# A graph attention stage: the order of its blocks, and how its matrix of edge counts is initialised

### Which function is being tuned?

```python
def _L0_gnn_ref(x, edge_index, W, att_src, att_dst, bias):   # N = 3125 nodes, H = 4 heads of C = 256
    xp = (x @ W).reshape(N, H, C)
    a_src = jnp.einsum('nhc,hc->nh', xp, att_src)
    a_dst = jnp.einsum('nhc,hc->nh', xp, att_dst)
    src = jnp.concatenate([edge_index[0], loops])            # 53125 edges, sorted by dst, and a loop for each node
    dst = jnp.concatenate([edge_index[1], loops])
    e = jax.nn.leaky_relu(a_src[src] + a_dst[dst], NEG_SLOPE)
    m = jax.ops.segment_max(e, dst, num_segments=N)
    ee = jnp.exp(e - m[dst])
    z = jax.ops.segment_sum(ee, dst, num_segments=N)
    alpha = ee / z[dst]
    out = jax.ops.segment_sum(xp[src] * alpha[:, :, None], dst, num_segments=N)
    return jax.nn.relu(out.reshape(N, H * C) + bias)
x = x + _L0_gnn_ref(_layernorm(x), edge_index, ...)
```

### What does the change do?

`RUNS` goes from three runs to seven shorter ones. Worked out from `visits_of`, the pairs before go 0 for 11 visits, 1 for 19, 0 for 14, 1 for 6: three changes of pair. After, they go 0 for 7, 1 for 12, 0 for 9, 1 for 7, 0 for 5, 1 for 4, 0 for 4, 1 for 2: seven changes.

The counts are initialised in one pass. In a matrix of 3125 columns stored flat, the diagonal cells are 3126 apart, so the whole store is 3125 rows of one followed by 3125 zeroes. GpSimd's indirect DMAs now wait for that pass instead of for the diagonal's. One row of zeroes for `x1` comes from the same tile.

```diff
-ZERO_PARTS = [5, 5, 5, 5, 5, 5, 4, 4]
-ZERO_AT = [0, 0, 1, 1, 2, 2]
+ROW = NODES + 1
+EYE_PARTS = [5, 4, 4, 4, 4, 4]
+EYE_AT = [0, 1, 2]
...
-RUNS = [11, 8, 6]
+RUNS = [7, 5, 4, 3, 2, 2, 2]
...
-                def clear(part):
-                    first = sum(ZERO_PARTS[:part])
-                    last = first + ZERO_PARTS[part]
-                    rows_dma(sp, cells[:, first * ZERO:last * ZERO].rearrange("p (a n) -> p a n", n=ZERO),
-                             zero[:, :].unsqueeze(1).broadcast_to([P, last - first, ZERO]), zeroed)
-
-                def clear_rest():
-                    rows_dma(sp, cells[:, whole * ZERO:whole * ZERO + rest], zero[:, 0:rest], zeroed)
-
-                def set_diagonal():
-                    sp.wait_ge(zeroed, (len(ZERO_PARTS) + 1) * ROWS_SEM)
-                    with nc.allow_non_contiguous_dma(reason="one cell of every row"):
-                        rows_dma(sp, diag, one[:, :].unsqueeze(2), diagonal)
+                def store_eye(part):
+                    first = sum(EYE_PARTS[:part])
+                    last = first + EYE_PARTS[part]
+                    rows_dma(sp, eyes[:, first:last, :], eye[:, :].unsqueeze(1).broadcast_to([P, last - first, ROW]), eye_out)
...
                     if t + 4 < NB:
                         load_x(t + 4)
-                    for part in range(2, len(ZERO_PARTS)):
-                        if ZERO_AT[part - 2] == t:
-                            clear(part)
-                    if t == ZERO_AT[-1]:
-                        clear_rest()
-                    if t == ZERO_AT[-1] + 2:
-                        set_diagonal()
+                    if t in EYE_AT:
+                        store_eye(3 + EYE_AT.index(t))
...
-                nc.vector.memset(zero[:, :], 0).then_inc(zero_made, 1)
-                nc.vector.memset(one[:, :], 1).then_inc(zero_made, 1)
+                nc.vector.memset(eye[:, :], 0).then_inc(eye_set, 1)
+                dve.wait_ge(eye_set, 1)
+                nc.vector.memset(eye[:, 0:1], 1).then_inc(eye_set, 1)
...
-                pool.wait_ge(diagonal, ROWS_SEM)
+                pool.wait_ge(eye_out, len(EYE_PARTS) * ROWS_SEM)
                 pool.sem_inc(issued, 1)
```

More of the change, by code:

```diff
@@ L609, in gat @@
         sb("beside", [P, 280], F32)
-        zero = sb("zero", [P, ZERO], U16)
+        eye = sb("eye", [P, ROW], U16)
         key_rm = sb("key_rm", [128, 4, P], F32)
@@ L627, in gat @@
         meet_i = sb("meet_i", [1, 1], F32)
-        one = sb("one", [P, NB], U16)
         pair = sb("pair", [2, P], F32R)
@@ L682, in gat @@
         xps = [xp0, xp1]
-        zero_made = own("zero_made")
-        zeroed = own("zeroed")
-        diagonal = own("diagonal")
+        eye_set = own("eye_set")
+        eye_out = own("eye_out")
         zero_out = own("zero_out")
@@ L764, in gat @@
         counts2 = counts[0:NODES * NODES, :].rearrange("(d s) o -> d (s o)", s=NODES)
-        cells = counts.rearrange("(p n) o -> p (n o)", p=P)
-        whole, rest = divmod(CELLS // P, ZERO)
-        diag = counts[:, :].rearrange("(p b s) o -> p b (s o)", b=NB, s=NODES + 1)[:, :, 0:1]
+        eyes = counts[:, :].rearrange("(p b s) o -> p b (s o)", b=NB, s=ROW)
         packed = FULL * 128 * P
@@ L850, in _ @@
                 store_ends(1, src_r)
-                sp.wait_ge(zero_made, 2)
-                clear(0)
                 sp.wait_ge(low_made, 2)
@@ L855, in _ @@
                     sp.dma_start(lows.rearrange("e (c r) -> r e c", c=4), low[:, :, :]).then_inc(low_stored, 16)
+                sp.wait_ge(eye_set, 2)
+                store_eye(0)
                 sp.wait_ge(low_stored, 16)
                 sp.dma_start(low_b[:, :, :], lows[:, 0:EG].partition_broadcast(NB)).then_inc(low_in, 16)
+                store_eye(1)
                 sp.wait_ge(w_lo_made, KC)
@@ L865, in _ @@
                 load_x(3)
-                clear(1)
-                sp.dma_start(x1[0:1, :], zero[0:1, :].bitcast(F32)).then_inc(zero_out, 16)
+                store_eye(2)
+                sp.dma_start(x1[0:1, :], eye[0:1, 2:2 + 2 * D].bitcast(F32)).then_inc(zero_out, 16)
                 for t in range(NB):
@@ L896, in load_counts @@
                         sp.wait_ge(zero_out, 16)
+                        sp.wait_ge(eye_out, len(EYE_PARTS) * ROWS_SEM)
                     if (1 - g, b) not in VISITS[:v]:
```

### What did one profiled run look like?

One profiled execution on the slowest core, in us unless ns is written; L12 is line 12 of the kernel. 1 busy time (PEld: TensorE's weight loads), 2 busy tenths in 40 slices (PEclk: granted clock), 3 DMA queues, 4 the chain that ended last, 5 costly groups with the idle time before them and its releaser, 6 DMA issues. The chain is left out here.

```text
span 4346.4 us, 52120 instructions
## 1 busy us (share of the span) xinstructions
PE 3897.4 (90%) x18567; PEld 3199.6 (74%) x18567; DVE 2581.9 (59%) x3763; ACT 1414.4 (33%) x1444; POOL 1534.9 (35%) x614
## 2 busy tenths in 40 slices
PE   6999595699999999994999996997997899898899
PEld 4667585588888888883888885885886677676687
DVE  6997774678888788884444442554443433333544
ACT  1111453466666666562121221001111222222100
POOL 0366798889998894001333330000000000000000
PEclk8999797899999999996999997998998899899899
DMA  8765622452224522514232224885223766754322
GB/s 256 94 69 60 113 30 25 73 108 49 49 49 81 97 50 50 131 34 125 76 90 80 90 81 134 240 237 166 76 85 90 133 110 123 127 107 94 110 87 71
DMA packets 497124, 429.03 MB, mean 99 GB/s; under 512 B 374285, under 2 KB 399712, under 8 KB 495941
## 3 DMA queue, kind: packets, MB, share of 16 engines
q1 hardware_dynamic: 320141, 425.56, 40.0%
q0 software_dynamic: 176800, 1.07, 4.4%
HBM read 303.04 MB, written 122.53 MB: 98 GB/s over the span
## 5 line engine op out<-in xcount | busy, mean ns | idle before, releaser
L1357 POOL DMA_INDIRECT counts<-gat_add,gat_cell x425 | 1277.4, 3006 | 399.0 <-issue 299.6
L1430 PE MATMUL gat_acc<-gat_xp,gat_flipped 125*125 125x257 f32 x5000 | 1232.4, 383 | 2.2 <-ACT gat_flipped L1016 1.3
L1430 PEld LDWEIGHTS gat_acc<-gat_xp,gat_flipped 125*125 125x125 f32 x5000 | 885.7, 190 | 107.8 <-ACT gat_flipped L1016 2.8
L1418 PEld LDWEIGHTS gat_turned<-ident,gat_wt 125*125 125x125 f32 x2500 | 401.9, 191 | 214.6 <-DVE gat_wt L1277 121.9
L1016 ACT ACTIVATE gat_flipped<-gat_turned 125x375 f32<-125x375 f32 (+1 forms) x800 | 371.9, 493 | 576.4 <-PE gat_turned L1418 576.3
L1418 PE MATMUL gat_turned<-ident,gat_wt 125*125 125x125 f32 x2500 | 408.8, 275 | 160.7 <-DVE gat_wt L1277 160.7
L1270 DVE SCALAR_TENSOR_TENSOR gat_wt<-gat_wt 125x3125 f32<-125x3125 f32 x100 | 341.4, 3414 | 107.0 <-ACT gat_wt L1004 107.0
L1859 PE MATMUL prop_acc<-prop_hh,prop_c_hi 125*125 125x512 f32 x1250 | 310.9, 405 | 65.8 <-ACT prop_hh L1799 56.3
L444 POOL TENSOR_TENSOR exp_x_rstd<-exp_x_var,exp_x_minus_half 125x1 f32<-125x1 f32 x25 | 13.5, 540 | 985.1 <-DVE exp_x_var L426 985.1
L1277 DVE TENSOR_TENSOR gat_wt<-gat_wt,gat_cnt 125x1625 f32<-125x1625 f32 x200 | 347.5, 1779 | 6.4 <-ACT gat_wt L1010 6.4
L1255 DVE CUSTOM_DVE_ANT_0 gat_wt<-gat_srow,gat_gone 125x3125 f32<-125x3125 f32 x100 | 341.1, 3411 | 7.8 <-DMA gat_srow<-score_rows 1.6
(11 more groups left out here) (209 smaller groups left out, 5760.8 us busy)
## 6 DMA issues: line engine op xcount, KB each, us to landing
gat_cnt<-counts SPq DMA_DIRECT2D x50, 683.6 KB
prop_cnt<-counts SPq DMA_DIRECT2D x50, 683.6 KB
val_cnt<-counts SPq DMA_DIRECT2D x25, 683.6 KB
counts<-gat_zero SPq DMA_DIRECT2D x6, 2240.0 KB
gat_x<-in_x SPq DMA_DIRECT2D x25, 448.0 KB
gat_xin<-in_x SPq DMA_DIRECT2D x50, 224.0 KB
x<-gat_x SPq DMA_DIRECT2D x50, 224.0 KB
mix_x<-x SPq DMA_DIRECT2D x25, 448.0 KB
```

What stands on the lines that cost most here:

```text
L1357: nc.gpsimd.indirect_dma_start(counts, bass.IndirectOffsetOnAxis(cell[:, q:q + 1], 0), add[:, q:q + 1], None, compute_op=ALU.add).then_inc ...
L1418: last = nc.tensor.transpose(turned[0:P, c % BUFS, b - START[c], 0:P], wt[:, u % 4, b * P:(b + 1) * P], ident[0:P, 0:P])
L1430: last = nc.tensor.matmul(acc[0:P, j, 0:C + 1], flipped[:, c % BUFS, b - START[c], :], xps[j][:, b, :], start=(b == 0), stop=(b == NB - 1))
```

### What were the times without the change?

| What | Before |
|---|---|
| time, median of 3 (lowest to highest) | 4359.88 us (4346.82 to 4360.58) |
| the profiled execution's own time | 4348.17 us |
| its span | 4346.4 us |
| TensorE matmul busy | 3897.4 us (90%) |
| VectorE / ScalarE / GpSimd busy | 2581.9 / 1414.4 / 1534.9 us |
| L1430 matmuls (attention product) | 5000, 1232.4 us |
| L1418 matmuls (transposes) | 2500, 408.8 us |
| L1357 indirect DMAs of GpSimd | 425, 1277.4 us |
| mean granted TensorE clock | 0.942 of full speed |

### Did it help?

Faster: a run takes 1.6% less time than it did.

The changed kernel takes 4284.3 us in the median of 4 runs (4280.3 to 4294.8), beside 4355.95 us (4346.82 to 4360.58), also of four runs, for the kernel before: a ratio of 0.9843 with a 95% interval of 0.9828 to 0.9858, or 72 us less. The two profiled executions have spans of 4285.5 and 4346.4 us, 60.9 us apart. The last matmul of the attention ends at 1921.0 us instead of 1982.5, 61.5 us earlier, so nearly all that the traces show happens ahead of that point. The 11 us between the traces' difference and the medians' lie within the spread of the runs.

What follows compares the result with a forecast made beforehand. TensorE was taken to bound the attention, held up from 600 to 900 us by waits for blocks of counts; 98 - 40 - 6 = 52 us off about 4357 us makes 4305 us, range 4278 to 4338 us.

Steps and rivals of the forecast that it cites:

- The waits of the first run: TensorE, 600 to 900 us: waits of blocks 8 to 11 fall away, about 90 us, block 7's shrinks or goes; 98 us gained.
- The earlier start of GpSimd: Indirect DMAs, begun at 145.5 us before, should begin some 20 us earlier without the pass for the diagonal.
- Ten us for a change of pair: Attention: each change of pair costs about 10 us, so four more make 40 us.
- The forecast's way to the slow side: Short runs: features cannot be reloaded beneath a neighbouring unit, each added change costs 27 us; about 4378 us; slower: chance 0.06.
- 6 us for waits at the ends of the runs: End of each run: GpSimd's margin is only some five groups, so 6 us allowed for waits that return.
- issues slower beside a busy TensorE: GpSimd's indirect DMAs in the attention: 27 groups per 100 us instead of 33 beside a busy TensorE, so it loses lead.
- moves nothing else: Initialisation of the counts: it lies beside the projection and moves nothing else.

### Why was the prediction right, and where its terms were off?

The forecast was 4305 us, between 4278 and 4338, and faster; 4284.3 us were measured. The main cause is the one that it named: TensorE waited in the first run of 11 new blocks because GpSimd needs longer for a block's counts (50 us and more) than the attention for a visit (27.1 us). Those five waits took 91.7 us of idle time. From 600 to 900 us 577 records were missing beside the full rate of 5.53 a us, which is 104 us: the rest lies with the lower clock after each wait (four transposes took 1.20 us right behind one and 0.60 us elsewhere; the granted clock was 0.80 to 0.88 in these stretches and 1.00 before them). The waits are gone with seven new blocks followed by visits that need none. With the new order alone the kernel took 4318.24 and 4327.01 us, 46 and 51 us less than the kernel before beside it; with the new initialisation alone 4357.46 us, 7 us less.

Point by point:

- The waits of the first run, 98 us to be gained. The step counted 90 us for blocks 8 to 11 and a part of the wait for block 7. In the profiled execution all 104 us went. This term was 6 us too small there, but not safely so: in another set of runs the changed kernel waited 19.25 us for block 7, with 115 groups of indirect DMAs issued by 560 us instead of 125. There the gain over the kernel before was 64 us instead of 72.
- The earlier start of GpSimd, some 20 us, estimated from the queue. It was 18.3 us (127.2 instead of 145.5). In each of the three sets of runs the new initialisation was 5 to 8 groups ahead of the old one by 560 us. That it adds something to the order is shown: 13.8 us on one chip, where both together took 4313.19 us and the order alone 4327.01.
- Ten us for a change of pair, 40 us for four more. Measured: 10.4 us in the trace, seven times, and 44 us for the four more (73 us instead of 29). The size was nearly right, but the mechanism was not looked at. The forecast's way to the slow side had the features arrive late; TensorE waited for them for 0.9 us in all. What is late is the block of counts that stands behind the features in the queue: its mask waited 11 to 15 us. With the counts issued ahead of the features, that wait was gone.
- 6 us for waits at the ends of the runs. In the profiled execution none of them reached TensorE, so this term was too large by 6 us. The margin of a few groups was nevertheless real. When the counts were issued ahead of the features, TensorE's waits in the changes fell from 52.2 to 12.5 us together, and 34.8 us of waits for blocks that GpSimd had not finished came at the ends of later runs. That kernel took 4282.2 us, 0.9811 of the kernel before beside it, where the changed kernel stands at 0.9843 and 0.9864: 14 to 23 us better across sets, worked out as those differences times 4360 us, and not the 73 us that seven changes seem to cost. So, as far as these traces show, most of the idle time in a change would otherwise have been a wait for GpSimd.
- GpSimd "issues slower beside a busy TensorE", 27 groups per 100 us instead of 33. The slower pace is real, but it goes with VectorE and not with TensorE: in the trace of the kernel before, from 500 to 1681 us, 24 indirect DMAs ran while TensorE was busy all the time and VectorE was not, and each took 1.98 to 2.00 us; the 78 that VectorE was busy beside from start to end took 4.4 us in mean. The loss of lead that the forecast drew from it came all the same.
- The initialisation "moves nothing else". The attention's first transpose came 2.9 us later than before in the profiled executions (482.2 against 479.3 us), but earlier with the new initialisation (484.4) than with the old one (487.2) in the last set. No effect of the change is shown.

The sum, then: 104 us gone with the first run's waits and some 2 us with a later one, 44 us of changes come and 3 us of later start, which makes 59 us. The two traces are 61 us apart; the forecast had 52. Its two mis-sized terms (98 for 104, 6 for 0) held back 12 us, and the 4 us more for the changes and the 3 us of later start took part of that again. The 11 us from there to the 72 us between the medians are not explained by the traces.

Why shrinking runs and not one short one: with runs of 7 and 18 blocks the kernel took 4535.41 us, TensorE waiting 279.4 us in 15 waits, twelve of them for new blocks of the long run. Repeated visits are what gives GpSimd its lead, and each run may only spend what the visits since the last one have earned.

### What carries over to other kernels?

Where a fast consumer follows a slow producer block by block, put work that needs no new block between the blocks, in portions that match the producer's lead, and count the lead at the end of each portion. A wait that is removed moves the consumer ahead, onto the next limit: price it by what ends last afterwards, not by its own length. In one queue, a load with a wait ahead of it holds back everything behind; look at which transfer is late, not at the largest one.

### What did the runs show of the hardware?

GpSimd's indirect DMAs take longer while VectorE is at work. The same stretch of the changed kernel for VectorE (first two lines) and GpSimd, start us and us:

```profile
1198.80 3.42 DVE L1256 SCALAR_TENSOR_TENSOR gat_wt<-gat_wt 125x3125 f32<-125x3125 f32 x1 [1.85 <-ACT gat_wt L989]
1213.57 0.99 DVE L1232 TENSOR_SCALAR gat_gone<-gat_cnt 125x3125 bf16<-125x3125 uint16 x1 [11.35 <-DMA gat_cnt<-counts]
```

```profile
1200.25 3.82 POOL L1343 DMA_INDIRECT counts<-gat_add,gat_cell  x1 [0.30 <-issue]
1204.38 1.99 POOL L1343 DMA_INDIRECT counts<-gat_add,gat_cell  x1 [0.30 <-issue]
1206.67 1.98 POOL L1343 DMA_INDIRECT counts<-gat_add,gat_cell  x1 [0.30 <-issue]
1208.96 1.99 POOL L1343 DMA_INDIRECT counts<-gat_add,gat_cell  x1 [0.30 <-issue]
1211.26 1.99 POOL L1343 DMA_INDIRECT counts<-gat_add,gat_cell  x1 [0.32 <-issue]
```

The one that begins beside a VectorE instruction takes 3.82 us, and those in the 11.35 us in which VectorE waits take 1.98 or 1.99 us each, though TensorE is busy all that time. It is so throughout: in the traces of the kernel before, of the changed one and of the one with runs of 7 and 18 blocks, all 178 indirect DMAs (from 500 us on, from 1000 us on in the last) in which VectorE was idle for 98% of the time or more took 1.98 to 2.00 us. So VectorE's waits pay GpSimd back: from 1200 to 1400 us GpSimd issued 68 groups in the kernel with runs of 7 and 18 blocks and 53 in the changed one. The Trainium skill's page "SBUF — State Buffer", under "Who interferes with whom", says that a VectorE instruction with two inputs in SBUF contends with a GpSimd instruction that reads SBUF; these durations agree with it, though no run here changes the number of inputs, so that this is the cause is not shown.

The pace of the indirect DMAs also differs between executions. By 560 us, 125, 118, 117 and twice 115 groups had been issued in five traces with the new initialisation, 120 and twice 110 in three with the old one; whether the chip or the single execution makes the difference is not shown. TensorE's wait for blocks 6 and 7 follows this number in all eight traces: none with 125 groups, 10.1 us with 120, 14.7 and 14.8 with 118 and 117, 17.0 and 19.3 with 115, 28.3 and 29.3 with 110. So a few groups decide whether TensorE waits, and how long.

While features were being loaded at a change of pair of the changed kernel, the queue took 6.30 us to issue one DMA, where the first of the same change had taken 0.33 us.
